# The next group's normalised input prepared in the round ahead, in the first attention of a two-layer cross-attention network

## What was changed

In the first attention (layer 0) the statistics of the next group start in unit 11 of the round ahead instead of unit 0 of its own, the normalisation goes from unit 1 to unit 13 of the round ahead, and `xt` from unit 2 to unit 15. `OWN` holds the times as they were; group 0 uses them, and its last transposes of Q and K go from unit 17 to 18. Group 1 has its own table, `SECOND`: statistics one unit before the rounds begin, normalisation in unit 0, `xt` in unit 1, first projection in unit 3 instead of 2. GpSimd computes the reciprocal deviation one V move earlier. `xt` waits for three of the four Q copies of the group ahead of it, and the last transposes of Q wait for XT's copy. On TensorE, ScalarE and VectorE the loop over rounds 1 and 2 is written out in layer 0; the second attention keeps its loop and its times.

```diff
--- before.py
+++ after.py
@@ -430,26 +430,36 @@
 
 
 
-        WHEN = ({"stats": 0, "var": 0, "xh": 1, "xt": 2, "project": (2, 3, 4, 5), "lo": (2, 3, 4, 5),
+        WHEN = ({"stats": -5, "var": -5, "xh": -3, "xt": -1, "project": (2, 3, 4, 5), "lo": (2, 3, 4, 5),
                  "turn": (6, 10, 14, 17), "move1": (6, 10, 14, 17), "move2": (7, 11, 15, 18), "move3": (8, 12, 16, 18)},
                 {"stats": 0, "var": 0, "xh": 1, "xt": 2, "project": (2, 3, 3, 4), "sum": (3, 3, 4, 4), "newton": 5,
                  "scale_k": 5, "scale_q": 5, "rope1": 5, "rope2": 5, "hi": (5, 8, 10, 12), "lo": (5, 9, 11, 13), "rest1": 6,
                  "rest2": 7, "turn": (6, 10, 13, 16), "move_q": (6, 10, 13, 16), "move1": (6, 10, 13, 16), "move2": (7, 11, 14, 17), "move3": (8, 12, 15, 17)})
 
-        FIRST = (dict(WHEN[0], project=(2, 3, 4, 7), lo=(2, 3, 4, 7), turn=(6, 13, 16, 17), move1=(6, 13, 16, 17),
+        EARLY_NORM = (0,)
+        OWN = dict(stats=0, var=0, xh=1, xt=2)
+        FIRST = (dict(WHEN[0], **OWN, project=(2, 3, 4, 7), lo=(2, 3, 4, 7), turn=(6, 13, 16, 18), move1=(6, 13, 16, 18),
                       move2=(6, 13, 16, 18), move3=(6, 13, 16, 18)),
-                 dict(WHEN[1], lo=(5, 8, 15, 15), turn=(6, 13, 16, 17), move_q=(6, 13, 16, 17), move1=(6, 13, 16, 17),
+                 dict(WHEN[1], **OWN, lo=(5, 8, 15, 15), turn=(6, 13, 16, 17), move_q=(6, 13, 16, 17), move1=(6, 13, 16, 17),
                       move2=(6, 13, 16, 18), move3=(6, 13, 16, 18), hi=(5, 8, 15, 15)))
 
+        SOON = dict(stats=-1, var=-1, xh=0, xt=1)
+        SECOND = (dict(WHEN[0], **SOON, project=(3, 3, 4, 5), lo=(3, 3, 4, 5)),
+                  WHEN[1])
+
+        def when_of(layer, group):
+            if isinstance(group, int) and group < 2:
+                return (FIRST, SECOND)[group][layer]
+            return WHEN[layer]
+
         def side_steps(layer, g, prepare):
 
             side = {}
-            for group, shift in ((g, -UNITS), (g + 1, 0)):
+            for group, shift in ((g, -UNITS), (g + 1, 0), (g + 2, UNITS))[0:3 if layer in EARLY_NORM else 2]:
                 if isinstance(group, int) and not 0 <= group < GROUPS:
                     continue
                 steps = prepare(group)
-                table = FIRST[layer] if isinstance(group, int) and group == 0 else WHEN[layer]
-                for name, when in table.items():
+                for name, when in when_of(layer, group).items():
                     for s, n in enumerate(when if isinstance(when, tuple) else (when,)):
                         if name in steps and 0 <= n + shift < UNITS:
                             side.setdefault(n + shift, []).append((steps[name], s))
@@ -458,7 +468,7 @@
         def first_steps(layer, prepare, done=(), step_scores=None, step_mt=None):
 
 
-            side = side_steps(layer, -1, lambda g: {n: f for n, f in prepare(g).items() if n not in done})
+            side = side_steps(layer, -1, lambda g: {n: f for n, f in prepare(g).items() if g or n not in done})
             for n in range(UNITS):
                 ahead = n + AHEAD - UNITS
                 if step_scores and 0 <= ahead < TILES:
@@ -576,7 +586,7 @@
             def move_v(L, layer, g, first, more):
 
                 for s in range(GROUP):
-                    if s == GROUP - 1 and more:
+                    if s == GROUP - (2 if layer in EARLY_NORM else 1) and more:
                         token_rstd(L, g + 1)
                     pool.wait_ge(L.v_ready, GROUP * g + s + 1)
                     if not first:
@@ -684,7 +694,7 @@
                 def prepare(g):
 
                     def xt(_):
-                        wait(pe, L.q_sb, GROUP * g)
+                        wait(pe, L.q_sb, GROUP * g - (1 if layer in EARLY_NORM else 0))
                         for s in range(GROUP):
                             transpose_xh(L, g, s, bank[SIDE[0]][:, s * S:(s + 1) * S])
 
@@ -693,6 +703,7 @@
                         dst = project_bank(layer, g, s)
                         if s == 0:
                             pe.wait_ge(L.xT_sb, g + 1)
+                            wait(pe, L.q_sb, GROUP * g)
                             pe.wait_ge(L.ctx_in, 16 * g + 16)
                         if s == 1:
                             k_moved(GROUP * g)
@@ -709,6 +720,8 @@
                         else:
                             pe.wait_ge(L.q_sb, GROUP * g + s)
                             k_moved(GROUP * g + s)
+                        if s == GROUP - 1 and layer in EARLY_NORM and g + 1 < GROUPS:
+                            pe.wait_ge(L.xT_sb, g + 2)
                         for w, ready in ((0, L.q_ps), (1, L.k_ps)):
                             for t in range(TILES):
                                 i = nc.tensor.transpose(bank[SIDE[w]][:, t * S:(t + 1) * S],
@@ -788,8 +801,12 @@
                     pe.wait_ge(fills, 6)
                     wait_taken(GROUP)
                 group(0, {})
-                with pe.Fori(1, GROUPS - 1) as g:
-                    group(g, {})
+                if layer in EARLY_NORM:
+                    for g in range(1, GROUPS - 1):
+                        group(g, {})
+                else:
+                    with pe.Fori(1, GROUPS - 1) as g:
+                        group(g, {})
                 group(GROUPS - 1, more)
 
             pe.wait_ge(const_in, 32)
@@ -1046,8 +1063,12 @@
                     return prepare(0)
                 first_steps(layer, prepare, done)
                 group(0, {})
-                with act.Fori(1, GROUPS - 1) as g:
-                    group(g, {})
+                if layer in EARLY_NORM:
+                    for g in range(1, GROUPS - 1):
+                        group(g, {})
+                else:
+                    with act.Fori(1, GROUPS - 1) as g:
+                        group(g, {})
                 group(GROUPS - 1, more)
 
             def ffn_xt(g, src):
@@ -1360,8 +1381,12 @@
                     return prepare(0)
                 first_steps(layer, prepare, done, step_max, step_mt)
                 group(0, {})
-                with dve.Fori(1, GROUPS - 1) as g:
-                    group(g, {})
+                if layer in EARLY_NORM:
+                    for g in range(1, GROUPS - 1):
+                        group(g, {})
+                else:
+                    with dve.Fori(1, GROUPS - 1) as g:
+                        group(g, {})
                 group(GROUPS - 1, more)
 
             token_stats(L0, 0)
```

## The computation

```python
x = x + L0_xattn(layernorm(x), ctx)     # x: 16 sequences x 128 tokens x 128 channels, float32
x = x + L0_ffn(layernorm(x))
x = x + L1_xattn(layernorm(x), ctx)
x = x + L1_moe(layernorm(x))

def L0_xattn(query, ctx):               # 16 heads of 8 channels
    q, k, v = query @ Wq.T, ctx @ Wk.T, ctx @ Wv.T
    att = softmax(q @ k.T / sqrt(8))    # per head
    return (att @ v) @ Wo.T
```

## Where the time went without the edit

| what | before |
|---|---|
| time, median of 3 runs | 577.03 us |
| profiled execution, its own time | 577.13 us |
| span of the profiled execution | 575.1 us |
| TensorE (PE) busy | 449.1 us, 78% |
| VectorE (DVE) busy | 406.9 us, 71% |
| ScalarE (ACT) busy | 330.1 us, 57% |
| GpSimd (POOL) busy | 141.3 us, 25% |
| mean granted TensorE clock | 0.893 |
| chain that ended last | PE 43%, DVE 30%, ACT 15%, issue 10% |

### Profiler output for the unedited kernel

One profiled execution on the slowest core, in us unless ns is written; L12 is line 12 of the kernel. 1 busy time (PEld: TensorE's weight loads), 2 busy tenths in 40 slices (PEclk: granted clock), 3 DMA queues, 4 the chain that ended last, 5 costly groups with the idle time before them and its releaser, 6 DMA issues.

```text
span 575.1 us, 10383 instructions
## 1 busy us (share of the span) xinstructions
PE 449.1 (78%) x3466; PEld 353.1 (61%) x3466; DVE 406.9 (71%) x1133; ACT 330.1 (57%) x745; POOL 141.3 (25%) x134
## 2 busy tenths in 40 slices
PE   3669889898579793766885886797787888999687
PEld 2446667565357572544664564565677777888676
DVE  3457857577858878658657857876587898884644
ACT  7567959689342143746854955975544726538230
POOL 3000100002421213122033032010363633624500
PEclk9679989899798896587987987999878999999898
DMA  7502112121000000010111110110000000000000
GB/s 204 197 2 56 38 38 48 27 50 42 14 6 2 0 19 19 19 38 18 39 34 23 33 23 15 27 38 15 1 1 0 1 2 19 1 14 7 1 18 19
DMA packets 24522, 16.80 MB, mean 29 GB/s; under 512 B 4128, under 2 KB 22176, under 8 KB 24352
## 3 DMA queue, kind: packets, MB, share of 16 engines
q1 hardware_dynamic: 24480, 16.26, 11.1%
HBM read 6.82 MB, written 1.05 MB: 14 GB/s over the span
## 4 chain that ended last, share of the span: by engine, by line
PE 43%; DVE 30%; ACT 15%; issue 10%; POOL 2%; ACTq 0%; DVEq 0%; POOLq 0%
PE bank L714 5%; PE bank L917 4%; PE bank L758 3%; PE bank L729 3%; PE bank L743 3%; ACT P L1029 3%; PE bank L741 3%; PE bank L767 2%; PE bank L702 2%; ACT KT L1017 2%; DVE negm L1328 2%; PE bank L861 2%; DVE XH L1209 2%; PE bank L862 2%; PE bank L863 2%
## 5 line engine op out<-in xcount | busy, mean ns | idle before, releaser
L1328 DVE TENSOR_REDUCE negm<-bank 128x4 bf16<-128x512 f32 x128 | 86.9, 686 | 14.7 <-PE bank L729 12.9
L1029 ACT ACTIVATE P<-bank 128x512 f32<-128x512 f32 x128 | 77.2, 604 | 25.0 <-PE bank L743 23.7
L729 PE MATMUL bank<-KD,QT 128*128 128x512 f32 x128 | 67.6, 540 | 14.6 <-DVE negm L1328 8.8
L714 PE MATMUL bank<-ident,QK 128*128 128x128 f32 x256 | 43.9, 328 | 37.0 <-DVE QK L1220 21.5
L743 PE MATMUL bank<-QD,KT 128*128 128x512 f32 x128 | 64.9, 507 | 0.0
L714 PEld LDWEIGHTS bank<-ident,QK 128*128 128x128 f32 x256 | 36.5, 171 | 45.8 <-DVE QK L1220 25.7
L741 PE MATMUL bank<-MT,sel 128*128 128x128 bf16 x512 | 54.4, 232 | 1.8 <-DVE MT L1337 1.8
L861 PE MATMUL bank<-wqkv_hi,QK 128*128 128x384 f32 x128 | 49.3, 385 | 3.0 <-DVE wide L1505 2.6
L574 POOL TENSOR_TENSOR rstd<-vpe,mhalf 128x4 f32<-128x4 f32 x16 | 16.2, 1013 | 136.2 <-DVE vpe L1203 136.2
L741 PEld LDWEIGHTS bank<-MT,sel 128*128 128x128 bf16 x512 | 32.1, 104 | 23.7 <-issue 17.8
L862 PE MATMUL bank<-wqkv_lo,QK 128*128 128x384 f32 x128 | 46.3, 361 | 0.0
(11 more groups left out here) (198 smaller groups left out, 1054.4 us busy)
## 6 DMA issues: line engine op xcount, KB each, us to landing
QD<-QT SPq DMA_DIRECT2D x128, 64.0 KB, 2.1
CT<-ctx_dram SPq DMA_DIRECT2D x8, 256.0 KB, 3.1
wide<-wqkv_dram SPq DMA_DIRECT2D x1, 1536.0 KB, 6.7
X<-x_dram SPq DMA_DIRECT2D x4, 256.0 KB, 5.2
out_dram<-X SPq DMA_DIRECT2D x4, 256.0 KB, 2.0
wmo<-wmo_dram SPq DMA_DIRECT2D x1, 512.0 KB, 6.9
wkv<-wkv_dram SPq DMA_DIRECT2D x2, 128.0 KB, 3.6
HT<-wg_dram SPq DMA_DIRECT2D x1, 192.0 KB, 5.3
```

The costliest lines, as they stand in the source:

```text
L714: i = nc.tensor.transpose(bank[SIDE[w]][:, t * S:(t + 1) * S], QK4[:, s, w, 4 * t:4 * t + 4].rearrange("p h a d -> p (h a d)"), ident[:])
L729: nc.tensor.matmul(bank[S_BANK[n % 2]][:], QT[:, s, t, :], KD[:, s % 2, t].rearrange("p j k -> p (j k)"), start=True, stop=True).then_inc( ...
L1029: nc.scalar.activation(P[:, n % PRING, :], bank[ST_BANK[n % 2]][:], ACT.Exp, scale=SCORE_SCALE)\
L1328: V_.tensor_reduce(negm[:, s, 4 * t:4 * t + 4], bank[S_BANK[n % 2]][:].rearrange("p (j k) -> p j k", j=4), AX, ALU.max, negate=True).then_ ...
```

## Expected

TensorE sets the pace. Rounds 1 and 2 win 3.8 us less 0.9 of new waits, 2.9 each, 5.8 in all; round 0 adds 2.5. Sum 8.3: 577.0 - 8.3 = 568.7 us, range 564.5 to 573.5.

## Measured

| | before | after |
|---|---|---|
| time, median | 577.13 us (4 runs, 575.67 to 577.34) | 567.29 us (4 runs, 566.5 to 568.8) |
| profiled execution, its own time | 577.13 us | 568.8 us |
| span of the profiled execution | 575.1 us | 566.8 us |
| mean granted TensorE clock | 0.893 | 0.901 |

What follows compares the result with a forecast made beforehand.

Steps and rivals of the forecast that it cites:

- Idle time and clock at the starts of rounds 1 and 2: Start of rounds 1 and 2, first attention: TensorE's 2.06 us wait for XT plus 1.7 us of slow clock, 3.8 us won each.
- The clock alone: After the idle stretch at the round's start: 10.5 us at 0.84 granted clock, 1.7 us lost against full speed.
- New waits in units 11 to 15: Units 11 to 15 of the round ahead: VectorE's added statistics and normalisation cost about 0.9 us through two score banks.
- Round 0: Start of round 0: same wait, 2.25 us, with a slow clock behind it; 2.5 us won, statistics moving only one unit.
- Written-out groups: Loop over rounds 1 and 2 written out: no effect, since round 0 already was and its units have the same gaps.
- Nothing behind the first attention holds the gain back: Behind the first attention: nothing waits for a transfer that would hold back the 8.3 us gain.
- The strongest way to a slower kernel: Two rounds: score-bank stalls of 3.1 us and 1.7 us clock drop cost 9.6, only 6.5 return; about 580 us; slower 0.05.

## Afterwards

### Why the prediction was right, and where its sizes missed

The kernel became 9.8 us faster by the medians (577.13 to 567.29 us, ratio 0.9838). The main cause is that ScalarE's copy of XT, for which TensorE waits before it can project, no longer stands behind the K copies of the last sequence of the group ahead. In the trace of before TensorE waited 2.06 us for it at the start of round 1 and then ran slowly. It was tested with everything as in the change but the transposes of the normalised input and that copy put back for groups 2 and 3: TensorE waited 2.71 us for XT again, the starts of rounds 1 and 2 (from the copy of one sequence's output O out of PSUM to the next) took 13.26 and 13.12 us instead of 8.75 and 8.74 us, and the kernel took 573.19 us beside 574.41 us of before. About half of the gain lies in round 0: with only group 1 prepared early and group 0's last transposes of Q and K one unit later the ratio was 0.9915, and with those transposes moved alone it was 1.0007 (0.9979 to 1.0034), no gain. So there the early preparation is the cause, but it was tested as a whole and not piece by piece.

The Trainium skill, page "PSUM — Partial Sum Buffer", section "Engine vs sequencer instructions", says that the queues of ScalarE and VectorE are strict FIFO. The traces agree: in before the operands of XT's copy were ready when the transposes ended at 70.69 us, but it started at 72.03 us, 0.48 us behind the start of the KT copy ahead of it in the queue.

Point by point:

- Idle time and clock at the starts of rounds 1 and 2, forecast at 2.06 + 1.7 = 3.8 us each: 4.60 and 4.65 us. The mechanism was right. The clock alone gives 1.54 us against 1.7 forecast: with TensorE's wait filled with matmuls nobody reads, the stretch kept a clock of 1.00 and took 11.67 us instead of 13.21 us. The forecast left out that the four transposes leave this stretch as well; they only move, and come back in the next point.
- New waits in units 11 to 15, forecast at 0.9 us per round and put down to VectorE: 2.2 us. This is the term that was mis-sized, and its cause was half missed. Statistics and normalisation alone, moved early, cost 0.7 us. The other 1.5 us come with the transposes: they wait 0.65 us for VectorE to take Q out of the bank they share, take 0.66 us themselves, and XT's copy pushes the KT copy back, for which the next transposes then wait 1.03 us where before they waited 0.41 us (first row below, from before; the three terms make 1.9 us, so they overlap in part with VectorE's 0.7 us). Gain and loss together are 2.4 us per round against 2.9 forecast.
- Round 0, forecast at 2.5 us: 4.4 us in the trace, and 4.9 us (0.9915, 0.9884 to 0.9946) in the times of the kernel with this part alone. It was too small because the prediction counted one wait of 2.25 us, while TensorE stood still twice there, 2.15 us for the K copies as well (second row, also from before). Moving the last transposes alone won nothing, since the wait only changed its name, to 2.50 us for the maximum; with XH ready sooner the transposes of the input run in the first gap (1.01 us at 30.72 us). XT is still waited for, but for 0.60 us only and ahead of the last transposes of Q and K, and the projection follows at 36.04 us without a wait (the two rows of after).

```profile
67.39 1.06 PE L714 MATMUL bank<-ident,QK 128*128 128x128 f32 x8 [0.41 <-ACT KT L1017]
...
32.84 1.94 PE L714 MATMUL bank<-ident,QK 128*128 128x128 f32 x8 [2.15 <-ACT KT L1017]
```

```profile
33.71 1.07 PE L727 MATMUL bank<-ident,QK 128*128 128x128 f32 x8 [0.60 <-ACT XT L991]
...
36.04 0.49 PE L712 MATMUL bank<-wq,XT 128*128 128x128 f32 x2
```

- The clock's part of round 0 has no fixed size. The windows run from group 0's third transposes of Q and K to the first copy of O, in before and in after, then in the kernel with only the last transposes moved and in the one with group 1 early as well (stretch, length, PE, PEld, DVE, ACT, POOL busy, clock, DMA, GB/s):

```profile
28.08:46.62 18.54, 14.14 (x97) 10.23 (x96) 11.14 (x35) 11.49 (x25) 1.44 (x2) 0.78 0.09 20
28.00:42.20 14.20, 11.81 (x97) 8.15 (x96) 9.40 (x23) 11.06 (x25) 1.80 (x3) 0.96 0.12 26
```

```profile
27.30:45.96 18.66, 13.30 (x97) 9.58 (x97) 11.33 (x35) 11.84 (x26) 1.44 (x2) 0.82 0.11 23
27.57:42.07 14.50, 12.57 (x97) 9.18 (x96) 9.39 (x23) 11.05 (x25) 1.79 (x3) 0.86 0.12 25
```

From before to after the stretch is 4.3 us shorter, of which 2.3 us are less busy time for the same 97 matmuls at a higher clock, and 2.0 us less idle time. In the second pair it is 4.2 us shorter, but 0.7 us of it are busy time and 3.4 us idle time.

- Written-out groups, forecast as nothing: ratio 1.0003 (0.9990 to 1.0015).
- Nothing behind the first attention holds the gain back: 406.3 us from the last copy of O to the end in before, 406.2 us in after.
- Not foreseen: round 3 lost 1.0 us. Its work is the same, but the windows between its first two copies of O, of before and then of after, show another clock (stretch, length, PE, PEld, DVE, ACT, POOL busy, clock, DMA, GB/s):

```profile
145.46:158.56 13.10, 6.48 (x66) 4.43 (x64) 11.28 (x25) 4.01 (x9) 5.39 (x3) 0.74 0.08 17
```

```profile
136.33:150.30 13.97, 8.63 (x66) 5.70 (x67) 11.12 (x25) 4.08 (x9) 5.23 (x3) 0.56 0.10 21
```

TensorE does the same 66 matmuls at a mean clock of 0.56 instead of 0.74. The long wait just ahead of this stretch is the same: 1.89 us in before and 1.90 us in after at the same matmul. But in after the next product with V already takes 1.08 us instead of 0.65 us, and the clock stays low until about 148.6 us (before, then after, then a window of after):

```profile
143.21 0.49 PE L776 MATMUL bank<-wo,OT 128*128 128x128 f32 x2 [1.89 <-ACT OT L1040]
...
144.39 0.65 PE L758 MATMUL bank<-P,V 128*32 128x128 f32 x16
```

```profile
133.92 0.49 PE L789 MATMUL bank<-wo,OT 128*128 128x128 f32 x2 [1.90 <-ACT OT L1057]
...
135.18 1.08 PE L771 MATMUL bank<-P,V 128*32 128x128 f32 x16
```

```profile
134.70:148.60 13.90, 8.56 (x61) 5.47 (x59) 11.59 (x22) 4.50 (x9) 6.86 (x4) 0.51 0.06 13
```

The kernel with only group 0's last transposes moved has a long stretch as well (14.48 us at a clock of 0.65), without any group prepared early, so it is not the early preparation as such. What decides it stays open, and with one trace of each kernel it is not known whether every execution has it: two of the four executions of after took 566.5 us at a mean clock of 0.906, the profiled one 568.8 us at 0.901.

That the sum came out near the measurement (568.7 against 567.29 us) is partly luck, because the errors offset each other: in the trace, 1.9 us too little for round 0 against 0.9 us too much for rounds 1 and 2 and the 1.0 us of round 3.

The strongest way to a slower kernel, a stall of the score banks with a clock drop, did not come about: at the end of round 0 there were stalls of 0.52, 0.65 and 1.03 us, but none took the clock down. The stretch from the first copy of O to the end of the round, 42.20 to 65.39 us, ran at 1.00.

### What to carry to other kernels

When an engine that copies out of PSUM for several consumers holds the critical one at the end of its queue, move that copy to a place where the queue is short, not only the arithmetic that feeds it: the arithmetic alone, moved early, won nothing at the next start (13.26 us, against 13.20 us with all of it left in its own round) and cost 0.7 us where it went. Price the place it moves to by what shares its buffer there: which copy must empty the bank before, and which transposes wait behind it. And count a wait of TensorE with what its clock does afterwards; here 2 us of waiting cost another 1.5 us at the starts of rounds 1 and 2.

### What the runs showed of the hardware

At the starts of rounds 1 and 2 an idle stretch of about 2 us was followed by half the clock. In before the wait of 2.06 us ended at 72.75 us, and L743 took 0.78 us at 75.04 us and again 0.48 us at 78.21 us:

```profile
75.04 0.78 PE L743 MATMUL bank<-QD,KT 128*128 128x512 f32 x1
...
78.21 0.48 PE L743 MATMUL bank<-QD,KT 128*128 128x512 f32 x1
```

```profile
73.90:76.70 2.80, 2.80 (x25) 1.70 (x23) 1.81 (x5) 1.22 (x4) 0.00 (x0) 0.50 0.00 0
```

In the kernel with fillers, with a wait of 0.28 us at the same place, the stretch ran at 1.00 throughout. The Trainium skill, page "TensorE: Matmul & The Clock Gate", part 1 on the clock gate, lists two states of the clock, 1.2 and 2.4 GHz. The rows agree: a window inside the slow stretch has a granted clock of 0.50, the stretches around it 1.00, and the same matmul takes 0.78 us in the one and 0.48 us in the other.

The length of the wait alone does not decide it. In round 3 TensorE waited 1.89 us in before and 1.90 us in after at the same matmul; in before the clock stayed at full speed behind it, in after it fell within about 1 us.

Added work can make a kernel faster: four matmuls nobody reads, put into TensorE's wait at each of two places, won 3.4 us (0.9940, 0.9916 to 0.9964).
